# Side work between attention tiles: layer 2 on VectorE in pieces of three tiles, layer 3 with its first batch in halves

## The chip, the cores and the metric

The kernel runs on one core of one Trainium2 chip. A core has TensorE (PE, matmul and transpose), VectorE (DVE), ScalarE (ACT), GpSimd (POOL) and SyncE (SP), each with a queue of its own that it works through in order; they meet at semaphores. The metric is the time of one launch in microseconds, as the median over repeated runs.

## The reference, cut to what matters

Four batches of 746 rows of 128 numbers go through a first stage and then four layers. Each layer is an attention and a feed-forward part, both on normed rows and both added to `h`:

```python
h = h + _L2_attn_ref(_layernorm(h, axis=-1), ...)   # differential attention: two softmaxes, one subtracted
h = h + _L2_ffn_ref(_layernorm(h, axis=-1), ...)    # 16 experts, the best two of each row
h = h + _L3_attn_ref(_layernorm(h, axis=-1), L3_attn_W_qk, L3_attn_W_v, L3_attn_b_v)
h = h + _L3_ffn_ref(_layernorm(h, axis=-1), ...)    # 10 experts, the best two, and a shared branch
```

The attention of layer 3 is causal:

```python
scores = jnp.einsum('bid,de,bje->bij', x, W_qk, x) * scale + (j - i) * SLOPE
attn = jax.nn.softmax(jnp.where(j > i, -jnp.inf, scores), axis=-1)
v = jnp.einsum('bjd,ed->bje', x, W_v) + b_v
return jnp.einsum('bij,bje->bie', attn, v)
```

## The kernel before, in words

The 746 rows of a batch are padded to 768 and lie in SBUF as NT = 6 tiles of 128 rows, so there are NTT = 24 tiles. `h` holds the running sum, `xn` the normed rows, `xT` the normed rows transposed. Three pairs of PSUM buffers (rings) carry everything: `wide` (scores), `turn` (transposes and projections, one ring for each half of a batch) and `accs` (outputs).

**A step of an attention loop.** Both attentions run a software pipeline over the 24 tiles (`for s in range(NTT + 3)` or `+ 4`). In step s TensorE writes the scores of tile s into `wide`, VectorE takes the row maximum (L2430 in layer 2, twice; L2475 in layer 3), ScalarE the exponential from PSUM with the row sum. In layer 2 VectorE then subtracts the two softmaxes of tile s-1 (L2440, L2441, L2444: a reciprocal, a factor and `d2`). TensorE transposes the probabilities of tile s-2 through `turn` (L536), ScalarE copies them back, TensorE multiplies by the values of tile s-3 into `accs`, and VectorE adds that to `h` (L2452, L2489). The scores of the next step stand behind all of this in TensorE's queue. In layer 3 tile t of a batch has only t + 1 tiles of keys, so its steps grow from t = 0 to t = 5.

**Side work.** Between these steps the engines prepare the next batch (`"A2"`, `"A3"`) and finish the one before for the feed-forward part (`"F2"`, `"F3"`). For a batch that is: add the gathered results of the experts of the layer before (`combine`, L2296, only where such results are due: in layer 2 for batches 0 and 1), statistics of its six tiles (`tile_stats` L1869, `variances` L1879 and L1881), the reciprocal root on GpSimd (`rsqrt`, L1323), the rows `xn` (`norm_result`, L1887), transposes into `xT` (`norm_turn`, L486), and then the projections: queries, keys and values in layer 2 (`project2`), queries `uT3` and values `v3` in layer 3 (`project3`). For `"F2"` also the logits of the router, which TensorE leaves in `turn[0]` and VectorE copies out (L1905) and searches (L1909, L1916). The table `STREAM` and `side_jobs` say in which step each phase stands: statistics, rows, turn, logits, index. On VectorE, statistics and rows stand at the end of a step, behind the addition to `h`; the logits and, in layer 2, the queries of the next batch (`queries2`, L2419) stand right behind the maxima. Before the first step of a stage, batch 0 is normed and projected as a whole.

**GpSimd's queue.** In layer 3 it fetches the experts' results from DRAM, one indirect DMA per tile and choice (`gather_results`, L1315: 12 for a batch, 48 in all), and in the same queue stand the reciprocal roots, the addition of a bias to `h` (`shift`, L1333) and three subtractions for the shared branch (`shared_inputs`, L1399 to L1401).

In the text, "step 9" is s = 9; scores(9) belongs to batch 1, tile t = 3. Batch b has the steps 6b to 6b + 5.

Of the kernel before, what the change touches and what calls it, by code (L numbers as in the profile page):

```python
# [60 lines left out]


# [32 lines left out]
STREAM = {"A1": ((9, 10, 11), (1, 2, 4)), "A2": ((3, 4, 6, 7, 8), (0, 1, 2)), "A3": ((4, 5, 7), (2, 3, 4))}  # L95
# [47 lines left out]
def build(nc, a, xs_dram, ys_dram, out):  # L143
    ctx = ExitStack()
    with ctx:
# [305 lines left out]
        def _(pe):  # L451
# [28 lines left out]
            def norm_turn(stage, b):  # L480

                for half in range(2):
                    pe.wait_ge(xn_ready, 2 * norm_count(stage, b) - 1 + half)
# [520 lines left out]
            def project3(b, what):  # L1004
                if what == 0:
                    turned("A3", b)
                for half in range(2):
                    opened(turn[half])
                    if what == 0:
                        ins = mm(turn[half].t[:, 0:HALF], W["wqk3"][:, :], xs(b, half * HALF, HALF))  # L1010
                    else:
                        for j in range(3):
                            ins = mm(turn[half].t[:, j * P:(j + 1) * P], xs(b, (3 * half + j) * P, P), W["wv3"][:, :])
                    filled(turn[half], ins, ("A3" + "uv"[what], b, half))

            def scores3(b, t):
                if t == 0:
                    for half in range(2):
                        moved("A3u", b, half)
# [10 lines left out]
            def values3(b, t):  # L1030
                if t == 0:
                    for half in range(2):
                        moved("A3v", b, half)
# [8 lines left out]
            norm_turn("A3", 0)  # L1042
            for what in range(2):
                project3(0, what)
            pe.wait_ge(consts_ready, 5)
            for s in range(NTT + 3):
                if s < NTT:
                    scores3(*divmod(s, NT))
                if s % NT == NT - 1 and s < NTT - NT:
                    project3(s // NT + 1, 0)  # L1050
                if s % NT == 0 and 0 < s < NTT:
                    project3(s // NT, 1)
                side_turns("A3", s)
# [4 lines left out]
                if s >= 3:  # L1058
                    values3(*divmod(s - 3, NT))

# [79 lines left out]
        def _(sp):  # L1140
# [30 lines left out]
            def tokens_out(i, b):  # L1171

                sp.wait_ge(xn_ready, 2 * norm_count(f"F{i}", b))
# [55 lines left out]
        def _(pl):  # L1229
# [80 lines left out]
            def gather_results(m, b, halves=(0, 1)):  # L1310

                for i in halves:
                    for k in range(m.k):
                        for g in half_tiles(m, b, i):
                            pl.indirect_dma_start(yg[:, k + 2 - m.k, g, :], None, ys_dram[0:m.blocks * P, :],  # L1315
                                                  bass.IndirectOffsetOnAxis(ap=pos_i[:, k, g:g + 1].bitcast(U32), axis=0),
                                                  bounds_check=m.blocks * P - 1, oob_is_err=False)\
                              .then_inc(yg_in[m.name, b, i], 16)

            def rsqrt():  # L1320
                rn[0] += 1
                pl.wait_ge(var_ready, rn[0])
                pl.tensor_tensor(rstd[:, :], ve[:, :], nhalf[:, :], ALU.pow).then_inc(rstd_ready, 1)  # L1323

            def shift(layer, b):

                pl.wait_ge(xn_ready, 2 * norm_count(f"A{layer}", b))
                if layer == 1:
                    pl.wait_ge(*free_of["bpo1",])
                if layer == 2:  # L1330
# [3 lines left out]
                                 ALU.add).then_inc(shifted, 1)  # L1334

            def norms(layer):
# [6 lines left out]
                if layer:  # L1343
                    results_out(m)
                    gather_results(m, 0)
                if layer == 3:
                    gather_results(m, 1, (0,))
# [11 lines left out]
                for what, b in NORMS:  # L1359
                    if what[1] == str(layer):  # L1360
                        if (what, b) == ("F3", B - 1):
                            continue
                        rsqrt()
                        if (what, b) == ("F3", 1):
                            shared_inputs(0)
                        if layer == 3 and what[0] == "A" and b + 1 < B:
                            gather_results(m, b + 1, (1,))
# [4 lines left out]
                        if layer == 3 and what[0] == "A" and b + 2 < B:  # L1372
                            gather_results(m, b + 2, (0,))
# [79 lines left out]
        def _(act):  # L1453
# [9 lines left out]
            def norm_turn(stage, b):  # L1463
                for half in range(2):
# [185 lines left out]
            def project2(b, what):  # L1650
                for half in range(2):
                    if what == 1:
# [5 lines left out]

            norm_turn("A2", 0)
            for what in range(1, 3):  # L1660
# [28 lines left out]
            def project3(b, what):  # L1689
                for half in range(2):  # L1690
                    if what == 0:
                        evac(turn[half], ("A3u", b, half), uT3[:, b % 2, half * HALF:(half + 1) * HALF], turn[half].t[:, 0:HALF],
                             scale=P ** -0.5)
                    else:
                        evac(turn[half], ("A3v", b, half), flat(v3[:, b % 2, 3 * half:3 * half + 3, :]), turn[half].t[:, 0:HALF])
# [6 lines left out]
            norm_turn("A3", 0)  # L1702
# [990 lines left out]
```

## Time and profile before

| | us |
|---|---|
| median of 3 runs | 1734.11 (1728.97 to 1737.76) |
| the profiled execution | 1731.37 |
| its span in the trace | 1729.6 |
| attention of layer 2, first scores to last addition | 902.96 to 1045.44 |
| attention of layer 3, end of the stage before to last addition | 1225.43 to 1344.87 |

The whole span is TensorE 81% busy, VectorE 64%, ScalarE 45%, GpSimd 27%. The profile is of one execution; each row of a timeline gives a start in us from the start of the span, the time taken, and in brackets how long the engine had been idle and who ended that. The two attentions that the change touches take 262 us of 1729.6, 15%.

### The profile page before, as it was taken

To read this page: it belongs to the slowest core of one execution; us is meant where nothing else is said; L and a number is where in the kernel's file an instruction comes from. 1 tells how busy PE (TensorE), PEld (TensorE's weight loads), DVE (VectorE), ACT (ScalarE), POOL (GpSimd) and SP (SyncE) were. 2 spreads that over 40 slices of the span, in tenths; PEclk is the share of its full clock that TensorE was granted. 3 is DMA by queue.
4 is the path that set the end of the run, shared out by engine and by line. 5 is a ranking of instruction groups with operands and counts; after the bars stand their busy time and mean duration, and the time that the engine had idled before them with its cause. 6 is when DMAs were issued, how large, how long until landed. Compare 5 with 4: busy or idle time off the path is not lost.

```text
span 1729.6 us, 40608 instructions
## 1 busy us (share of the span) xinstructions
PE 1398.0 (81%) x15056; PEld 1009.6 (58%) x15056; DVE 1109.7 (64%) x2932; ACT 774.0 (45%) x1991; POOL 464.2 (27%) x458
## 2 busy tenths in 40 slices
PE   3899999989974958894947883699389778899896
PEld 2455555555553946673935562699267435688754
DVE  3698988989865426665437876555367143478757
ACT  1555555555521525561315551365145222478711
POOL 4000000000002542200751100355573024434274
PEclk8899999999995979896978996699699889999998
DMA  5324232323304210222215001123114000012221
GB/s 89 88 52 94 69 81 57 94 58 83 73 23 132 69 34 11 56 106 74 63 32 183 10 19 47 38 70 70 45 42 144 19 1 1 20 49 60 48 56 52
DMA packets 99474, 104.27 MB, mean 60 GB/s; under 512 B 18390, under 2 KB 77063, under 8 KB 98773
## 3 DMA queue, kind: packets, MB, share of 16 engines
q1 hardware_dynamic: 89365, 81.36, 17.9%
q0 software_dynamic: 9920, 20.34, 5.1%
q8 instruction: 126, 2.06, 0.5%
q14 instruction: 63, 0.52, 0.1%
HBM read 52.26 MB, written 18.31 MB: 41 GB/s over the span
## 4 chain that ended last, share of the span: by engine, by line
PE 60%; DVE 19%; issue 8%; ACT 6%; POOL 4%; DMA 2%; SPq 1%; ACTq 0%; POOLq 0%; DVEq 0%
PE wide L478 28%; PE accs L478 14%; PE turn L478 12%; POOL shared L1315 3%; ACT shared L1459 3%; DVE shared L2011 2%; DVE attn_w L2036 2%; ACT shared L1798 2%; DVE shared L2239 1%; PE turn L486 1%; DVE xn L1887 1%; PE turn L536 1%; DVE st L1869 1%; DVE nm L2430 1%; PE turn L746 1%
## 5 line engine op out<-in xcount | busy, mean ns | idle before, releaser
L478 PE MATMUL wide<-shared 128*128 128x128 f32 (+2 forms) x3104 | 431.6, 360 | 33.7 <-ACT shared L1459 20.2
L478 PEld LDWEIGHTS wide<-shared 128*128 128x128 f32 (+2 forms) x3104 | 273.0, 180 | 131.3 <-issue 72.6
L478 PE MATMUL accs<-shared 128*128 (+6 forms) x2762 | 274.0, 265 | 59.2 <-DVE shared L2188 47.2
L478 PEld LDWEIGHTS accs<-shared 128*128 128x128 f32 (+2 forms) x2762 | 250.3, 171 | 71.0 <-issue 43.4
L1298 POOL DMA_INDIRECT shared<-xs,idx x172 | 177.0, 1029 | 284.3 <-PE turn L746 150.8
L1459 ACT ACTIVATE shared<-wide,attn_w 128x746 f32<-128x746 f32 x192 | 169.4, 882 | 187.0 <-DVE attn_w L2036 186.8
L1323 POOL TENSOR_TENSOR rstd<-ve,nhalf 128x6 f32<-128x6 f32 x35 | 46.9, 1341 | 727.8 <-DVE ve L1881 715.6
L2036 DVE TENSOR_REDUCE attn_w<-wide 128x1 f32<-128x746 f32 x192 | 177.3, 924 | 59.7 <-PE wide L478 58.3
L1459 ACT ACTIVATE shared<-wide,shared 128x128 f32<-128x128 f32 x564 | 158.0, 376 | 104.2 <-PE wide L478 70.7
L2011 DVE STREAM_TRANSPOSE shared<-shared 128x768 f32<-128x768 f32 x192 | 185.5, 966 | 0.0
L1315 POOL DMA_INDIRECT shared<-ys,pos_i x138 | 142.3, 1031 | 92.6 <-issue 39.2
L1459 ACT ACTIVATE shared<-turn 128x384 f32<-128x384 f32 (+4 forms) x218 | 95.9, 460 | 49.7 <-PE turn L478 26.3
L486 PE MATMUL turn<-ident,xn 128*128 128x128 f32 x180 | 34.2, 326 | 99.4 <-issue 51.9
L486 PEld LDWEIGHTS turn<-ident,xn 128*128 128x128 f32 x180 | 23.3, 163 | 112.7 <-issue 70.7
L2224 DVE COPY shared<-shared 128x512 f32 x116 | 50.4, 435 | 59.0 <-issue 49.0
L1459 ACT ACTIVATE xT<-turn 128x384 f32<-128x384 f32 (+1 forms) x60 | 27.4, 482 | 124.6 <-PE turn L486 124.1
L478 PE MATMUL turn<-shared,w_sh 32*64 32x192 f32 x1536 | 74.6, 331 | 6.7 <-DVE h L1971 5.3
L2239 DVE TENSOR_SCALAR shared<-wide,shared 128x128 f32<-128x128 f32 x224 | 63.1, 344 | 25.8 <-ACT shared L1798 24.1
L1459 ACT ACTIVATE shared<-wide,nm 128x746 f32<-128x746 f32 (+3 forms) x72 | 57.0, 796 | 43.0 <-DVE nm L2430 33.0
L478 PEld LDWEIGHTS turn<-shared,w_sh 32*64 32x64 f32 x1536 | 57.0, 133 | 30.2 <-issue 25.6
L478 PE MATMUL accs<-shared,w_sh 32*64 32x192 f32 x1536 | 74.4, 332 | 0.0
L478 PE MATMUL accs<-shared,attn_w 32*64 32x192 f32 x1536 | 73.8, 328 | 0.4 <-issue 0.4
(318 smaller groups left out, 2406.2 us busy)
## 6 DMA issues: line engine op xcount, KB each, us to landing
attn_w<-attn_w SPq DMA_DIRECT2D x128, 96.0 KB, 2.1
w_sh<-attn_w SPq DMA_DIRECT2D x128, 96.0 KB, 2.1
ys<-shared SPq DMA_DIRECT2D x172, 64.0 KB, 1.5
shared<-in_L2w SPq DMA_DIRECT2D x32, 256.0 KB, 5.3
shared<-shared SPq DMA_DIRECT2D x30, 192.0 KB, 3.0
xs<-xn SPq DMA_DIRECT2D x14, 384.0 KB, 2.8
shared<-in_L3w SPq DMA_DIRECT2D x20, 256.0 KB, 5.7
shared<-in_L0w SPq DMA_DIRECT2D x16, 256.0 KB, 5.6
```

Source lines behind the costliest of these rows:

```text
L478: return pe.matmul(o, l, r, start=start, stop=stop)
L486: ins = pe.transpose(turn[half].t[:, j * P:(j + 1) * P], xn[:, b * NT + 3 * half + j, :], ident[:, :])
L536: ins = pe.transpose(turn[half].t[:, (j - 3 * half) * P:(j - 3 * half + 1) * P], src[:, j * P:(j + 1) * P], ident[:, :])
L1298: pl.indirect_dma_start(xg[:, j % XG, :], None, xs_dram, bass.IndirectOffsetOnAxis(ap=idx[:, j:j + 1].bitcast(U32), axis=0), bounds_check= ...
L1315: pl.indirect_dma_start(yg[:, k + 2 - m.k, g, :], None, ys_dram[0:m.blocks * P, :], bass.IndirectOffsetOnAxis(ap=pos_i[:, k, g:g + 1].bitc ...
L1323: pl.tensor_tensor(rstd[:, :], ve[:, :], nhalf[:, :], ALU.pow).then_inc(rstd_ready, 1)
L1459: ins = act.activation(dst, src, func, **kw)
L1798: ins = act.activation(e3[:, j % 2, c, :], wide[j % 2].t[:, 0, c * P:(c + 1) * P], ACT.Exp, bias=bias[:, c, j:j + 1])
L2011: dve.transpose(pT0[:, n % 2, r % 2, r // 2, :], p0[:, g % 2, :]).then_inc(turned0, 1)
L2036: dve.tensor_reduce(nm0[:, n % 2, r:r + 1], wide[g % 2].t[:, :, 0:SC], AX.XY, ALU.max, negate=True).then_inc(max_ready, 1)
L2224: dve.tensor_copy(w1c[:, s % 2, :], w[:, bass.ds(e, 1), 0:4 * P].rearrange("p a c -> p (a c)"))\
L2239: ins = dve.tensor_scalar(r3[:, c, :], wide[j % 2].t[:, 0, c * P:(c + 1) * P], biasm[:, c, j:j + 1], -1.0, ALU.add, ALU.max)
```

## The change

- **Layer 2, VectorE.** The side work stands between `d2` and the addition to `h`, and in pieces: statistics of three tiles, the other three with the variance a step later, rows of three tiles in each of two steps. The logits of `"F2"` are copied and searched there too, the indices a step later. TensorE's places (`STREAM["A2"]`) stay.
- **Layer 2, queries.** ScalarE copies the projected queries out of PSUM (scale 0.25, bias scaled once before) instead of VectorE.
- **Layer 3, first batch.** Adding, statistics, reciprocal root, rows, transposes and projections of batch 0 go by halves; the steps 0 to 2 start on the first half. ScalarE runs one exponential on a single column first.
- **Layer 3, other batches.** A table `side3` takes the place of `STREAM["A3"]`. For batch q, with m = 6(q-1): first half added in step m+1 (before m), second half in m+3 (before m+1), statistics in m+3 (before m+2), rows in m+4 (before m+3), the turn in m+4 as before. All of it stands ahead of the addition to `h`. For `"F3"` the steps stay.
- **Layer 3, GpSimd.** The gathers go tile by tile (`norms3`); `shared_inputs(0)` stands behind the root of `("F3", 2)`, not of `("F3", 1)`.

```diff
+def side2(s):
+    jobs = []
+    for q in range(B - 1):
+        m = NT * (q + 1)
+        jobs += [("stats", "F2", q, (0,), m + 3), ("stats", "F2", q, (1,), m + 4), ("variance", "F2", q, (), m + 4),
+                 ("rows", "F2", q, (0,), m + 5), ("rows", "F2", q, (1,), m + 6),
+                 ("maxima", "F2", q, (), m + 9), ("indices", "F2", q, (), min(m + 10, NTT + 3))]
...
+def side3(s):
+    jobs = [("u", "A3", 0, (0,), 0), ("v", "A3", 0, (0,), 1),
+            ("add", "A3", 0, (1,), 1), ("stats", "A3", 0, (1,), 1), ("rows", "A3", 0, (1,), 2), ("late turn", "A3", 0, (1,), 2),
+            ("u", "A3", 0, (1,), 3), ("v", "A3", 0, (1,), 3),
+            ("add", "A3", 1, (0,), 3), ("add", "A3", 1, (1,), 5), ("stats", "A3", 1, (0, 1), 5), ("rows", "A3", 1, (0, 1), 5),
+            ("late turn", "A3", 1, (0, 1), 5), ("u", "A3", 1, (0, 1), 6), ("v", "A3", 1, (0, 1), 6)]
+    for q in range(2, B):
+        m = NT * (q - 1)
+        jobs += [("add", "A3", q, (0,), m + 1), ("add", "A3", q, (1,), m + 3), ("stats", "A3", q, (0, 1), m + 3),
+                 ("rows", "A3", q, (0, 1), m + 4), ("turn", "A3", q, (0, 1), m + 4),
+                 ("u", "A3", q, (0, 1), m + 5), ("v", "A3", q, (0, 1), m + 6)]
+    for q in range(B - 1):
+        m = NT * (q + 1)
+        jobs += [("stats", "F3", q, (0, 1), m + 4), ("rows", "F3", q, (0, 1), m + 5), ("turn", "F3", q, (0, 1), m + 7)]
...
-STREAM = {"A1": ((9, 10, 11), (1, 2, 4)), "A2": ((3, 4, 6, 7, 8), (0, 1, 2)), "A3": ((4, 5, 7), (2, 3, 4))}
+STREAM = {"A1": ((9, 10, 11), (1, 2, 4)), "A2": ((3, 4, 6, 7, 8), (0, 1, 2))}
...
+            def norms3(m):
...
+                gather(0, 0, 1, 2, 3)
+                rsqrt(slice(0, 3))
+                gather(0, 4, 5)
+                gather(1, 0, 1)
+                rsqrt(slice(3, NT))
+                gather(1, 2)
+                shift(3, 0)
+                gather(1, 3, 4, 5)
+                gather(2, 0, 1)
+                rsqrt()
...
+                for q in range(2, B):
+                    gather(q + 1, 0, 1)
+                    rsqrt()
+                    gather(q + 1, 2)
+                    rsqrt()
+                    shift(3, q)
+                    gather(q + 1, 3, 4, 5)
+                rsqrt()
+                shared_inputs(0)
...
+                    if what == 0:
+                        evac(turn[half], ("A2q", b, half), qk2[:, b % 2, 0, half * HALF:(half + 1) * HALF],
+                             turn[half].t[:, 0:HALF], ACT.Identity, bias=W["bqk2"][:, 0:1], scale=0.25)
...
-                if s and (s - 1) % NT == 3 and s <= NTT - NT:
-                    queries2((s - 1) // NT + 1)
-                if s:
-                    side_norms("A2", s - 1, (4,))
                 if 1 <= s < NTT + 1:
...
+                side2_norms(s)
                 if 3 <= s < NTT + 3:
...
-                side_norms("A2", s, (0, 1))
```

**VectorE, layer 2, the end of step 15 and step 16.** `nm` are maxima, `lg`, `m8` and `i8` the logits and their maxima and indices, `h<-accs` the addition to `h`. Before:

```order
L2430 TENSOR_REDUCE nm<-wide1 128x1 [waits wide1_full]
L1905 COPY lg<-turn0 128x96 [waits turn0_full]
L1909 MAX m8<-lg 128x8 [waits turn0_free]
...
L1916 MAX_INDEX i8<-m8,lg 128x8 [waits v_step]
...
L2440 RECIPROCAL rs2<-ssum 128x2 [waits wide1_free,wide0_free]
...
L2444 SCALAR_TENSOR_TENSOR shared<-shared,rs 128x746 [waits v_step]
L2452 SCALAR_TENSOR_TENSOR h<-accs0,rs2,h 128x128 [waits shifted,accs0_full]
...
L1869 BN_STATS st<-h 128x6 x5
...
L1881 TENSOR_SCALAR ve<-mv 128x6 [waits v_step]
L2430 TENSOR_REDUCE nm<-wide0 128x1 [waits wide0_full]
...
L2419 TENSOR_SCALAR shared<-turn0,w_bqk2 128x384 [waits turn0_full]
```

And after the change:

```order
L2537 TENSOR_REDUCE nm<-wide1 128x1 [waits wide1_full]
L2543 RECIPROCAL rs2<-ssum 128x2 [waits wide1_free,wide0_free]
...
L2547 SCALAR_TENSOR_TENSOR shared<-shared,rs 128x746 [waits v_step]
L1998 COPY lg<-turn0 128x96 [waits turn0_full]
L2002 MAX m8<-lg 128x8 [waits turn0_free]
...
L1961 BN_STATS st<-h 128x6 x2
L2556 SCALAR_TENSOR_TENSOR h<-accs0,rs2,h 128x128 [waits shifted,accs0_full]
L2537 TENSOR_REDUCE nm<-wide0 128x1 [waits wide0_full]
...
L2543 RECIPROCAL rs2<-ssum 128x2 [waits wide1_free,wide0_free]
...
L2009 MAX_INDEX i8<-m8,lg 128x8 x5
...
L1974 TENSOR_SCALAR ve<-mv 128x6 [waits v_step]
```

The next maximum has only the addition to `h` ahead of it now; the copy of the logits has the reciprocal and `d2` ahead of it, and the queries are gone from this queue.

**VectorE, layer 3, steps 7 to 9.** `h<-shared,gw,h` is the addition of gathered results. Before, from the first row of step 7 on:

```order
L2475 TENSOR_REDUCE nm<-wide1 128x1 [waits wide1_full]
...
L2296 SCALAR_TENSOR_TENSOR h<-shared,gw,h 128x128 [waits yg_in_L2_2_1,v_step]
...
L2489 SCALAR_TENSOR_TENSOR h<-accs0,rs3,h 128x128 [waits accs0_full,combined]
L2475 TENSOR_REDUCE nm<-wide0 128x1 [waits wide0_full]
...
L1869 BN_STATS st<-h 128x6 [waits v_step]
...
L1881 TENSOR_SCALAR ve<-mv 128x6 [waits v_step]
L2489 SCALAR_TENSOR_TENSOR h<-accs1,rs3,h 128x128 [waits accs1_full]
L2475 TENSOR_REDUCE nm<-wide1 128x1 [waits wide1_full]
...
L1887 TENSOR_SCALAR xn<-h,mv,rstd 128x128 [waits rstd_ready,v_step]
```

And after, from the first row of step 8 to the rows in step 10:

```order
L2596 TENSOR_REDUCE nm<-wide0 128x1 [waits wide0_full]
...
L2608 SCALAR_TENSOR_TENSOR h<-accs1,rs3,h 128x128 [waits accs1_full,v_step]
L2596 TENSOR_REDUCE nm<-wide1 128x1 [waits wide1_full]
...
L2389 SCALAR_TENSOR_TENSOR h<-shared,gw,h 128x128 [waits yg_in_L2_2_1,v_step]
...
L1961 BN_STATS st<-h 128x6 [waits combined]
...
L1974 TENSOR_SCALAR ve<-mv 128x6 [waits v_step]
L2608 SCALAR_TENSOR_TENSOR h<-accs0,rs3,h 128x128 [waits shifted,accs0_full]
L2596 TENSOR_REDUCE nm<-wide0 128x1 [waits wide0_full]
...
L1980 TENSOR_SCALAR xn<-h,mv,rstd 128x128 [waits rstd_ready,v_step]
```

The second addition has moved from step 7 to step 9, the statistics behind it from step 8 to step 9, the rows from step 9 to step 10.

**GpSimd, start of layer 3.** `DMA shared<-ys,pos_i` is a gather. Before:

```order
L1315 DMA shared<-ys,pos_i 128x128 x17
L1323 TENSOR_TENSOR rstd<-ve,nhalf 128x6 [waits var_ready]
L1315 DMA shared<-ys,pos_i 128x128 x6
L1333 TENSOR_TENSOR h<-h,w_bv3 128x768 [waits xn_ready]
L1315 DMA shared<-ys,pos_i 128x128 x6
L1323 TENSOR_TENSOR rstd<-ve,nhalf 128x6 [waits var_ready]
```

After:

```order
L1373 DMA shared<-ys,pos_i 128x128 x7
L1381 TENSOR_TENSOR rstd<-ve,nhalf 128x3 [waits var_ready]
L1373 DMA shared<-ys,pos_i 128x128 x8
L1381 TENSOR_TENSOR rstd<-ve,nhalf 128x3 [waits var_ready]
L1373 DMA shared<-ys,pos_i 128x128 x2
L1391 TENSOR_TENSOR h<-h,w_bv3 128x768 [waits xn_ready]
L1373 DMA shared<-ys,pos_i 128x128 x10
L1381 TENSOR_TENSOR rstd<-ve,nhalf 128x6 [waits var_ready]
```

The first root waits behind 8 gathers instead of 18 (the first gather of each stands in a row of its own that isn't shown). The last gather of batch 1 now has two roots and the bias ahead of it, before it had one root.

## Rows read from the trace of the kernel before

**Rows 1.** The page's part 4: the chain that ended last, by engine.
```profile
PE 60%; DVE 19%; issue 8%; ACT 6%; POOL 4%; DMA 2%; SPq 1%; ACTq 0%; POOLq 0%; DVEq 0%
```

**Rows 2.** Stretches (busy us per engine, instructions, granted clock, DMA): layer 2, layer 3's start, step 4.
```profile
960.00:990.00 30.00, 27.46 (x185) 19.59 (x186) 24.68 (x80) 19.50 (x46) 3.14 (x2) 1.00 0.05 14
1226.00:1250.00 24.00, 0.00 (x0) 0.00 (x0) 5.33 (x25) 0.00 (x0) 18.52 (x19) 0.53 0.18 47
1270.00:1275.00 5.00, 4.21 (x17) 3.07 (x18) 2.70 (x10) 2.23 (x5) 3.85 (x4) 0.68 0.15 39
```

**Rows 3.** Timeline, layer 2, steps 10 to 12.
```profile
955.96 1.53 PE L478 MATMUL wide<-shared 64*128 64x373 f32 x8
...
958.24 1.77 DVE L2430 TENSOR_REDUCE nm<-wide 128x1 f32<-128x746 f32 x2
...
960.68 0.98 PE L536 MATMUL turn<-ident,shared 128*128 128x128 f32 x6 [1.71 <-DVE shared L2419]
...
962.94 1.53 PE L478 MATMUL wide<-shared 64*128 64x373 f32 x8
...
965.34 1.23 ACT L1459 ACTIVATE shared<-turn,w_bqk 128x384 f32<-128x384 f32 x2 [3.15 <-PE turn L478]
...
968.44 1.53 PE L478 MATMUL wide<-shared 64*128 64x373 f32 x8
```

**Rows 4.** Timeline, layer 2, step 21: logits of batch 1.
```profile
1022.14 0.25 DVE L1905 COPY lg<-turn 128x96 f32<-128x96 f32 x1
...
1022.53 1.48 PE L536 MATMUL turn<-ident,shared 128*128 128x128 f32 x6 [1.65 <-DVE lg L1905]
...
1024.33 1.00 DVE L2444 SCALAR_TENSOR_TENSOR shared<-shared,rs 128x746 f32<-128x746 f32 x1
```

**Rows 5.** Timeline, GpSimd, layer 3: first and 18th gather, first root.
```profile
1226.27 0.99 POOL L1315 DMA_INDIRECT shared<-ys,pos_i  x1 [15.29 <-DVE nm L2464]
...
1248.38 1.00 POOL L1315 DMA_INDIRECT shared<-ys,pos_i  x1 [0.30 <-issue]
1249.40 1.36 POOL L1323 TENSOR_TENSOR rstd<-ve,nhalf 128x6 f32<-128x6 f32 x1
```

**Rows 6.** Timeline, layer 3's start: second half added, first scores, table load.
```profile
1243.21 1.66 DVE L2296 SCALAR_TENSOR_TENSOR h<-shared,gw,h 128x128 f32<-128x128 f32 x6 [6.21 <-DMA shared<-ys,pos_i]
...
1258.70 0.27 PE L478 MATMUL wide<-wmask,ident 128*128 128x128 bf16 x2
...
1259.41 1.28 ACT L1459 ACT_TABLE_LOAD   x1
```

**Rows 7.** Timeline, layer 3: turn of batch 1 in step 4; scores(6).
```profile
1270.57 0.55 PE L486 MATMUL turn<-ident,xn 128*128 128x128 f32 x3 [3.24 <-DVE xn L1887]
...
1279.05 0.28 PE L478 MATMUL wide<-wmask,ident 128*128 128x128 bf16 x2
```

**Rows 8.** Timeline, layer 3: scores(8), statistics, scores(9), rows, scores(11), scores(12).
```profile
1285.11 0.49 PE L478 MATMUL wide<-wmask,ident 128*128 128x384 bf16 x2
...
1286.95 1.26 DVE L1869 BATCH_NORM_STATS2 st<-h 128x6 f32<-128x128 f32 x6
...
1287.53 0.38 PE L478 MATMUL wide<-wmask,ident 128*128 128x256 bf16 x2
...
1290.50 1.63 DVE L1887 TENSOR_SCALAR xn<-h,mv,rstd 128x128 f32<-128x128 f32 x6 [0.62 <-POOL rstd L1323]
...
1293.44 0.49 PE L478 MATMUL wide<-wmask,ident 128*128 128x384 bf16 x2
...
1298.25 0.28 PE L478 MATMUL wide<-wmask,ident 128*128 128x128 bf16 x2
```

**Rows 9.** Timeline, VectorE, layer 3: rows of `("F3", 0)`.
```profile
1301.47 1.63 DVE L1887 TENSOR_SCALAR xn<-h,mv,rstd 128x128 f32<-128x128 f32 x6 [4.86 <-POOL rstd L1323]
```

**Rows 10.** Timeline, layer 3: `shared_inputs(0)` on GpSimd and the rows of `("F3", 1)`.
```profile
1318.51 1.45 POOL L1399 TENSOR_TENSOR attn_w<-xT 128x754 f32<-128x754 f32 x1
1318.65 4.96 DVE L1887 TENSOR_SCALAR xn<-h,mv,rstd 128x128 f32<-128x128 f32 x6
```

More of the change, by code:

```diff
@@ L1030, in values3 @@
             def values3(b, t):
-                if t == 0:
-                    for half in range(2):
-                        moved("A3v", b, half)
+                if t % 3 == 0:
+                    moved("A3v", b, t // 3)
                 moved("T3", b, t, 0)
@@ L1059, in _ @@
                     values3(*divmod(s - 3, NT))
+                for what, stage, q, halves in side3(s):
+                    if what == "late turn":
+                        norm_turn(stage, q, halves)
             pe.wait_ge(loaded["mix3"], n_loads["mix3"])
@@ L1344, in norms @@
                     results_out(m)
+                if layer == 3:
+                    norms3(m)
+                    return
+                if layer:
                     gather_results(m, 0)
[L1346 to L1347 removed]
                 if layer == 1:
@@ L1461, in evac, with norm_turn @@
                     ins.then_inc(ring.free, 1)
-            def norm_turn(stage, b):
-                for half in range(2):
+            def norm_turn(stage, b, halves=(0, 1)):
+                for half in halves:
                     n = HALF if half == 0 else T - HALF
@@ L1657, in project2 @@
                              turn[half].t[:, 0:HALF])
+            from_max()
             norm_turn("A2", 0)
-            for what in range(1, 3):
+            for what in range(3):
                 project2(0, what)
@@ L1688, in _, with queries3, keys3 @@
             act.wait_ge(stage_done, 7)
[L1689 to L1695, printed above, removed]
+            def queries3(b, halves):
+                for half in halves:
+                    evac(turn[half], ("A3u", b, half), uT3[:, b % 2, half * HALF:(half + 1) * HALF], turn[half].t[:, 0:HALF],
+                         scale=P ** -0.5)
+            def keys3(b, halves):
+                for half in halves:
+                    evac(turn[1 - half], ("A3v", b, half), flat(v3[:, b % 2, 3 * half:3 * half + 3, :]),
+                         turn[1 - half].t[:, 0:HALF])
             def probs_turned3(b, t, half):
@@ L1720, in _ @@
                     probs_turned3(*divmod(s - 2, NT), 1)
+                for what, stage, q, halves in side3(s):
+                    if what == "late turn":
+                        norm_turn(stage, q, halves)
             act.wait_ge(loaded["mix3"], n_loads["mix3"])
@@ L2414, in _, with side2_norms @@
             dve.tensor_scalar(bvo[0:1, :], accs[1].t[0:1, 0:P], lamv[0:1, 2:3], None, ALU.mult).then_inc(accs[1].free, 1)
-            def queries2(b):
-                for half in range(2):
-                    see("A2q", b, half)
-                    dve.tensor_scalar(qk2[:, b % 2, 0, half * HALF:(half + 1) * HALF], turn[half].t[:, 0:HALF],
-                                      W["bqk2"][:, 0:1], 0.25, ALU.add, ALU.mult).then_inc(turn[half].free, 1)
+            dve.tensor_scalar(W["bqk2"][:, 0:1], W["bqk2"][:, 0:1], 0.25, None, ALU.mult).then_inc(max_ready, 1)
+            def side2_norms(s):
+                for what, stage, q, halves in side2(s):
+                    if what == "add":
+                        combine_before("A2", q)
+                    if what == "stats":
+                        if stage == "F2" and halves == (0,):
+                            for name, t in last_adds["2"]:
+                                moved(name, q, t)
+                        tile_stats(q, range(3 * halves[0], 3 * halves[0] + 3), h)
+                    if what == "variance":
+                        variances()
+                    if what == "rows":
+                        norm_result(q, range(3 * halves[0], 3 * halves[0] + 3), halves == (0,))
+                    if what == "maxima":
+                        logits_max(stage, q)
+                    if what == "indices":
+                        settle()
+                        logits_index(stage, q)
             combine_before("A2", 0)
             norm(0)
-            queries2(0)
             for s in range(NTT + 4):
```

156 lines of the change are left out of this document (95 added, 61 removed).

## The prediction

> **What bounds the kernel now.** I read the chain of waits by engine first: TensorE holds 60% of it and VectorE 19% [rows 1], so time is won where TensorE is kept waiting by another engine. The table of stretches shows the two kinds of place. In the middle of layer 2's attention TensorE is busy 27.5 us of 30 at full clock, with VectorE at 24.7 [rows 2]: only about 8% is left there. At layer 3's start it does nothing for 24 us. What fills a step of either layer, and which of its waits reach TensorE, the timeline must say.
>
> **Layer 2, what goes.** A step is judged from scores to scores. Step 10 lasts 962.94 - 955.96 = 6.98 us: statistics stand ahead of the maxima, which start at 958.24, and then the queries' copy is on VectorE, so that TensorE stands 1.71 us for `turn` [rows 3]. Step 11 is the same step with the keys' projection, which ScalarE copies in 1.23 us, and lasts 5.50 [rows 3]. With the copy on ScalarE and nothing ahead of the maximum a query step should become a key step. ScalarE's exponential then waits behind that copy, and that price is inside the 5.50. Three steps are of this kind (4, 10, 16): 6.3, 7.0 and 7.5 us by the same timeline, the shown one being the middle, so 20.7 - 16.5 = -4.2. In three more (7, 8, 13) a whole set of statistics or rows delays the maxima without a query: by 0.3 to 0.7 each, -1.5. The pieces go into VectorE's wait for the output ahead of its addition to `h`, which costs nothing while a step is 5.4 long: of step 10's maxima, 1.77, `d2`, 1.00 [rows 3, 4], two small operations and a statistics piece (half of 1.26 [rows 8], plus the variance, about 1.3 together) comes some 5.
>
> **Layer 2, what comes.** The logits' copy moved behind the reciprocal and `d2`. TensorE's next transposes wait for exactly that copy: 1.65 us idle in step 21, where the copy ends at 1022.39 and they start at 1022.53 [rows 4]. The copy now has `d2`, 1.00 us [rows 4], and two one-column operations ahead (about 0.4, an estimate): +1.4, in steps 15 and 21, +2.8. The most that can hide is all of it, if TensorE had slack there; the row shows none. At the tail, steps 22 to 25 carry indices, statistics and both rows pieces with no projection to hide them: the last maximum +0.3, and the second half of the rows stands behind the last `d2`, ahead of the transposes of the rows in TensorE's queue: +1.0 (half of 1.63 [rows 8] and a hand-over). Layer 2: -4.2 - 1.5 + 2.8 + 1.3 = **-1.6 us**, between -5.7 (everything added hides) and +1.5 (steps 15 and 21 put TensorE's clock down once more, see below).
>
> **Layer 3, the start.** GpSimd issues a gather every 1.30 us: (1248.38 - 1226.27)/17 [rows 5]. Half a batch is 6, so the first half is on VectorE at about 1235.3 (the second, after 12, is at 1243.21 [rows 6]). The root waits for 8 gathers, not 18, and scores(0) comes near 1244.5 instead of 1258.70 [rows 6], the table load of 1.28 aside. That is 14 us earlier, but not the gain. Steps 0 to 5 need batch 1 by their end, and its last gather is now later: 24 gathers of 1.30, two roots of 1.36 [rows 5], the bias (about 1.8, on GpSimd in the same timeline) and 2.0 of idling ahead of the first root give 1226.27 + 37.7, near 1264, landed at 1265.7. Then come, in order: adding half a batch, 1.66 [rows 6]; statistics to rows, 1290.50 - 1286.95 = 3.55 [rows 8] less the 0.62 waited is 2.9, and the rest from rows to scores(6), which at half clock took 1258.70 - 1250.8 for the first batch less its value projection, near 6. Scores(6) falls near 1276.5 against 1279.05 [rows 7]: **-2.5**. Bounds: -4 (full clock), 0.
>
> **Layer 3, the steady batches.** This is the largest term. Before, statistics stand in step 8, at 1286.95, 1.84 behind scores(8); scores(11) starts at 1293.44, 6.49 after them, over root, rows (VectorE waits 0.62 for the root, TensorE in turn for the rows), turn, transposes and values [rows 8]. That is one chain with no slack. Now the statistics stand in step 9 behind the maximum and behind the second addition: about 2.3 after scores(9) (1.84 with a wider tile, an estimate), plus 1.66 [rows 6], so 4.0, and scores(11) 6.5 later: 10.5 after scores(9), where it was 1293.44 - 1287.53 = 5.91 [rows 8]. +4.6 less 0.2 for the emptier step 8: **+4.4 for batch 2, and +4.4 for batch 3** (steps 15 to 17, same pattern). Behind the waiting turn in TensorE's queue stand transposes, values and scores(11); everybody waits for these. Bounds: 0, if the turn waits for something else anyway, and +6.
>
> TensorE then stands about 5 us in steps 10 and 16. After 3.24 us of standing in step 4 [rows 7] its next stretch, 1270 to 1275, had a granted clock of 0.68 of full speed [rows 2], between the levels of 1.2 and 2.4 GHz; of the 4.21 us in which it was busy there, 4.21 x (1 - 0.68) = 1.3 would have been saved at full clock, and with the weight loads I put the loss at 1.3 to 1.7. The two new waits start from fuller stretches, so I take a little less, 1.2 for each, **+2.4**, bounds 0 and +4. The page TensorE: Matmul & The Clock Gate of the Trainium skill (Part 1, What's actually happening) says that an idle array falls to 1.2 GHz, half its clock, and is raised only after sustained work; by that rule each wait costs the full loss, and the trace of step 4 agrees.
>
> **Layer 3, what is recovered.** VectorE stood 4.86 us for the root of `("F3", 0)`, which stood behind six gathers [rows 9]. Now only one tile's two gathers are ahead of it. The late maximum of step 12 reached scores(14) by about **-1.7** (batch 2's first two steps took 1.7 more than their work; bounds 0 and -4.9).
>
> **Layer 3, the end.** `shared_inputs(0)` slowed the rows of `("F3", 1)`: 4.96 us instead of 1.63 [rows 9, 10], beside three subtractions of 1.45 on GpSimd. That was in step 17, where TensorE had other work; now it meets the rows of `("F3", 2)` in step 23, and the last turn, transposes and two values stand behind these rows: 3.3 longer, of which TensorE has 0.7 to give, **+2.6** (bounds 0, +3.3). The rule for this is in SBUF — State Buffer of the Trainium skill, Who interferes with whom: VectorE in a two-port mode and GpSimd hold their common port pair for a whole instruction and the other stops. By it the two still meet, since one root releases both; the row agrees.
>
> Layer 3: -2.5 + 4.4 + 4.4 + 2.4 - 1.7 + 2.6 = **+9.6**.
>
> **Sum.** -1.6 + 9.6 = +8.0. On the profiled execution, 1731.37 (its span 1729.6), that is 1739.4. The median shown is 2.7 above that execution, so I predict 1734.1 + 8.0 = **1742**. It is 0.46% over, just inside the 0.5% (8.7 us) that I take as the least that a measurement of this kernel can tell from no change.
>
> **Rivals.** *A deeper loss (the clock decides).* TensorE falls to its lower level in each new wait: steps 10 and 16 of layer 3, and steps 15 and 21 of layer 2, where it stands 1.65 + 1.4 = 3.1. Each then costs up to 1.7 more than in a fast stretch. From 8.0: +1.0 for layer 3, +3.1 for layer 2, and the start's gain at its bound of 0, +2.5: +14.6, **1749**. For it: step 4. Against: half of the waits are short.
> *GpSimd is the true bound of layer 3 (faster).* Place: the root of batch 2 in step 9 and 10. If it is the gathers' queue that sets the pace, VectorE's statistics have slack in steps 9 and 15, and the terms 4.4 + 4.4 + 2.4 vanish while the shorter queue gives all of the 4.86 and a start of -4: 8.0 - 11.2 - 3.2 - 1.5 = -7.9, and with the copies of the logits hidden too, -10.7: **1724**. It decides where the 48 issues, 62 us, fill the time from 1226 to the last turn. For it: the waits for the root [rows 5, 9]. Against: the root waited 0.62 only in step 9, right behind the statistics.
> *Half of it.* The gathers of batch 1 arrive earlier than I reckon, or the moved addition finds VectorE's idle time: the steady term is 2 per batch. 8.0 - 4.8 - 1.2 = +2: **1736**.
> *The change doesn't do what it says* (queries still late): then the -4.2 is lost, +12, 1746; I count it with the deeper loss.
>
> **How the numbers follow.** My forecast 0.44 (1735 to 1749), the deeper loss 0.20, half of it 0.18, GpSimd the bound 0.18. Slower by over 0.5% (above 1742.8): 0.21 of the forecast, nearly all of the deeper loss, 0.40. Faster by over 0.5% (below 1725.4): most of the last case and a little of the others, 0.17. Within: 0.43. The range takes in the faster case and most of the deeper loss: 1724 to 1753.
>
> **What would show it.** In the profile after: queries copied by ScalarE and steps 4, 10, 16 of layer 2 near 5.5 us; the transposes behind the logits' copy waiting 1.9 and 3.1 us; scores(0) of layer 3 near 1244 minus 1.6, scores(6) near 1275; from scores(9) to scores(11) 10.5 us and the first turn of step 10 released by VectorE's rows after about 5 us of waiting; no wait for the root of `("F3", 0)`; rows of about 4.9 us in step 23. If scores(9) to scores(11) takes under 7 us, the forecast is wrong by its largest term.

## The result, and the profile after

The changed kernel took 1746.16 us (median of 5 runs, 1743.93 to 1748.39) beside 1732.89 before: 13.3 us or 0.79% slower, ratio 1.0079, 95% interval 1.0062 to 1.0096. The forecast was 1742, +8.0. The direction and the range held; the size was 5 us short. The profiled execution took 1746.16, its span 1744.4, where the span before was 1729.6: the two traces differ by 14.8 us.

I compare them piece by piece: from scores to scores, and in layer 3 from the first gather (before 1226.27, after 1225.03), so that what differs ahead of it by chance drops out. The first piece is the chain by engine of the page after, to be held against [rows 1]:

```profile
PE 61%; DVE 17%; issue 9%; ACT 6%; POOL 4%; DMA 1%; SPq 1%; DVEq 0%; POOLq 0%; ACTq 0%
```

It hardly moved, and it says nothing of the cause. The stretches of after do (busy us by engine, granted clock, DMA share, GB/s); the first two answer to [rows 2]:

```profile
960.00:990.00 30.00, 27.14 (x182) 18.74 (x180) 24.23 (x75) 18.67 (x44) 4.46 (x3) 1.00 0.05 14
1225.00:1250.00 25.00, 7.91 (x24) 4.96 (x24) 8.20 (x36) 3.34 (x10) 18.26 (x19) 0.54 0.17 43
1292.00:1299.00 7.00, 6.09 (x20) 4.26 (x21) 3.83 (x20) 2.23 (x5) 5.30 (x5) 0.51 0.07 20
1020.00:1024.00 4.00, 3.53 (x17) 3.56 (x18) 1.47 (x11) 0.98 (x2) 0.00 (x0) 0.50 0.02 4
```

TensorE now works 7.9 us of the 25 at layer 3's start, where it did nothing. But in two stretches it runs at its lower level, 1.2 GHz: in layer 3 from 1292 to 1299, in layer 2 from 1020 to 1024. Ahead of each it stood for VectorE. First layer 3, steps 9 to 11, in the timeline of after; the same steps before are [rows 8]:

```profile
1284.44 0.38 PE L527 MATMUL wide<-wmask,ident 128*128 128x256 bf16 x2
...
1286.74 1.67 DVE L2389 SCALAR_TENSOR_TENSOR h<-shared,gw,h 128x128 f32<-128x128 f32 x6
...
1288.44 1.26 DVE L1961 BATCH_NORM_STATS2 st<-h 128x6 f32<-128x128 f32 x6
...
1292.00 1.63 DVE L1980 TENSOR_SCALAR xn<-h,mv,rstd 128x128 f32<-128x128 f32 x6 [0.49 <-POOL rstd L1381]
...
1292.91 1.67 PE L535 MATMUL turn<-ident,xn 128*128 128x128 f32 x6 [4.95 <-DVE xn L1980]
...
1296.01 0.85 PE L527 MATMUL wide<-wmask,ident 128*128 128x384 bf16 x2
```

Scores(9) at 1284.44, the second half added behind its maximum, statistics at 1288.44, exactly the 4.0 of the forecast; then the turn waits 4.95 for the rows. Scores(11) come 11.57 after scores(9), where it was 5.91. Of the 7.57 from statistics to scores(11), 1.08 is more than the 6.49 before: the turn and what follows run at the lower level (1.67 us for six transposes, before 0.55 for three, twice).

In layer 2, steps 15 and 21 of after show the same wait for the logits' copy [rows 4] with two outcomes:

```profile
986.68 0.85 PE L585 MATMUL turn<-ident,shared 128*128 128x128 f32 x6 [1.81 <-DVE lg L1998]
987.37 1.50 PE L527 MATMUL accs<-shared 128*128 128x128 f32 x12
...
1020.07 0.25 DVE L1998 COPY lg<-turn 128x96 f32<-128x96 f32 x1
...
1020.47 1.51 PE L585 MATMUL turn<-ident,shared 128*128 128x128 f32 x6 [3.01 <-DVE lg L1998]
...
1021.78 2.77 PE L527 MATMUL accs<-shared 128*128 128x128 f32 x12
```

The waits forecast were 1.9 and 3.1. Behind 1.81 the twelve matmuls take 1.50, behind 3.01 they take 2.77. The kernel before was already slow in that place: in [rows 4] the six transposes behind the wait take 1.48, in step 15 of after 0.85. The forecast read the wait from that row and not the clock; `before_again` below comes back to it.

Three more places. At the end, in step 23, the rows of `("F3", 2)` now meet `shared_inputs(0)`, as those of `("F3", 1)` did [rows 10]:

```profile
1348.62 1.44 POOL L1481 TENSOR_TENSOR attn_w<-xT 128x754 f32<-128x754 f32 x1
1348.75 4.96 DVE L1980 TENSOR_SCALAR xn<-h,mv,rstd 128x128 f32<-128x128 f32 x6 [0.33 <-POOL rstd L1381]
...
1353.00 0.55 PE L535 MATMUL turn<-ident,xn 128*128 128x128 f32 x3 [2.06 <-DVE xn L1980]
```

In steps 6, 12 and 18 something stands for which the forecast had no term. Before, the value projection followed the scores at once; now it waits for ScalarE to empty a ring, and so do the transposes behind it (step 12):

```profile
1302.75 0.28 ACT L1541 ACTIVATE shared<-turn 128x128 f32<-128x128 f32 x1
...
1303.08 1.60 PE L527 MATMUL turn<-w_wv,xT 128*128 128x128 f32 x12 [0.20 <-ACT shared L1541]
...
1305.36 0.74 PE L585 MATMUL turn<-ident,shared 128*128 128x128 f32 x5 [0.67 <-ACT shared L1541]
```

From scores(12) to scores(13) it takes 4.50 us, before 3.64. And the root of `("F3", 0)` is no longer waited for: the rows that waited 4.86 [rows 9] start at 1300.71 with no wait.

### The profile page after: what moved, and what is told of

It reads as the page before. It is cut to its first block, busy times and chain, and to the rows that moved or that the text cites. A ratio compares the mean times of both kernels' runs of the same rounds, so it can differ in the third digit from the quotient of the medians.

```text
span 1744.4 us, 40608 instructions
## 1 busy us (share of the span) xinstructions
PE 1412.8 (81%) x15044; PEld 1020.9 (59%) x15056; DVE 1106.7 (63%) x2926; ACT 779.7 (45%) x2000; POOL 464.8 (27%) x459
## 4 chain that ended last, share of the span: by engine, by line
PE 61%; DVE 17%; issue 9%; ACT 6%; POOL 4%; DMA 1%; SPq 1%; DVEq 0%; POOLq 0%; ACTq 0%
PE wide L527 29%; PE accs L527 15%; PE turn L527 12%; POOL shared L1373 3%; ACT shared L1541 3%; DVE shared L2104 2%; DVE attn_w L2129 2%; ACT shared L1890 2%; PE turn L535 1%; DVE shared L2332 1%; PE turn L585 1%; DVE xn L1980 1%; DVE shared L2276 1%; POOL rstd L1381 1%; PE turn L795 1%
## 5 line engine op out<-in xcount | busy, mean ns | idle before, releaser
L1381 POOL TENSOR_TENSOR rstd<-ve,nhalf 128x6 f32<-128x6 f32 (+1 forms) x36 | 47.3, 1315 | 737.2 <-DVE ve L1974 725.0
L527 PE MATMUL turn<-shared,attn_w 32*64 32x192 f32 x1536 | 73.4, 327 | 0.5
```

Of the source, the lines that this page charges most:

```text
L527: return pe.matmul(o, l, r, start=start, stop=stop)
L1381: pl.tensor_tensor(rstd[:, part], ve[:, part], nhalf[:, part], ALU.pow).then_inc(rstd_ready, 1)
```

## The experiments

All are compared with the kernel before, which ran on the same chip beside them; its medians there were 1731.4 to 1731.9. A gain named below is the difference to the changed kernel's 1746.2, which did not run beside them, and the intervals reach some 2 to 4 us to each side: so the traces, not the medians, carry the small terms.

**Which half costs: `only2` and `only3`.** The first is the kernel before with layer 2's part of the diff alone (`side2`, the loop of layer 2 on VectorE, `project2` with the queries on ScalarE); the second is the changed kernel without that part.

> The kernel before with the change of layer 2's attention alone. Read from the two traces, from the end of the last result added ahead of layer 2 (888.5 before, 886.6 after) to the end of the last addition to h (1045.4, 1045.9): 2.4 us longer. Theory A (the parts are independent, the trace of after is typical): about +2.4 us, ratio 1.0014, steps 4, 10 and 16 at 5.5 us, steps 15 and 21 at 7.1 and 9.0, TensorE at half clock in step 3 and again at 1036. Theory B (the clock's dips in step 3 and in the tail are chance, and the forecast's working holds): -1.6 us, ratio 0.999, no half clock in step 3.

Measured: 1731.9, ratio 1.0000 (0.9989 to 1.0011). In its trace steps 4, 10 and 16 take 5.50, 5.50 and 5.51 us, step 15 7.12, step 21 9.01, the tail from scores(23) 16.1 (before 13.9), and step 3, at half clock, 7.38. The steps are those of theory A, the time is not: +2.4 lies outside the interval, which ends at +1.9. Theory B's time, -1.6, lies inside it, but its mark, no half clock in step 3, failed. The comparison behind theory A was at fault, as the next two runs show.

> The changed kernel with layer 2's attention as before, so layer 3's change alone. From the first gather to the last addition to h the traces give 118.6 us before and 134.5 after. Theory A: the whole loss is here, +15.9 less what chance gave between the stages, ratio 1.008 to 1.009, scores(9) to scores(11) 11.6 us, likewise scores(15) to scores(17). Theory B (layer 2's change feeds into layer 3, through the clock or the weights' transfers): less than 10 us, ratio under 1.006.

Measured: 1746.4, ratio 1.0084 (1.0071 to 1.0097), 14.7 us more than before, where the whole change cost 13.3: the loss is layer 3's. From first gather to last addition 133.5 us; from scores(9) to scores(11) 11.56. Theory A stands. But this kernel, with layer 2 as before, has half clock in step 3 (7.39 us, in the trace of before 4.79), and a step 21 of 5.76 where the trace of before had 7.40. So neither of these two differences is the change's.

> The kernel before once more, for a second trace. Theory A (the half clock in step 3 of layer 2 and at the beginning of step 21 comes and goes by itself, since only3, with the old layer 2, had the first and not the second): steps 3 and 21 of layer 2 differ from the first trace by up to 2.6 and 1.6 us, all other steps agree within 0.1 and layer 3 within 1 us in all. Rival (the changed program causes the fall in step 3, by its code's length or its layer 3's loads): step 3 takes 4.8 us again.

Measured, in one execution: step 3 7.24, step 21 5.76, the other steps within 0.25 (forecast 0.1) but for step 22 (5.70 for 5.24), layer 3 118.65 us from first gather to last addition (118.60 in the first trace). Theory A, the rival's 4.8 us did not come. The stretches of that second trace show the late rise of the clock:

```profile
920.00:925.00 5.00, 4.97 (x24) 3.50 (x21) 3.06 (x5) 2.58 (x6) 0.00 (x0) 0.55 1.12 331
925.00:930.00 5.00, 4.01 (x22) 2.27 (x21) 3.01 (x5) 2.56 (x8) 0.00 (x0) 1.00 1.13 342
```

and the first trace, the one I had forecast from, an early one:

```profile
920.00:925.00 5.00, 4.66 (x36) 3.37 (x33) 3.42 (x6) 3.34 (x8) 0.00 (x0) 1.00 1.12 331
```

Step 21 shows the same from the other side. Its transposes in this second trace, to be held against [rows 4]:

```profile
1024.48 0.85 PE L536 MATMUL turn<-ident,shared 128*128 128x128 f32 x6 [1.65 <-DVE lg L1905]
```

The same wait of 1.65, once with the lower clock behind it (step 21 7.40) and once without (5.76). Over all traces in which the logits' copy stands in its old place, the wait is 1.65 and the clock fell behind it in four of eight (`before`, `logits_first`, `best_try`, `best_shift`: step 21 6.4 to 7.4; the other four 5.76). Behind 3.01 it fell in all five.

Held against this second trace (143.56 us from scores(0) to the last addition), layer 2's change costs 144.21 - 143.56 = +0.7 us by the trace of `only2`, and the measurement, 0 within 1.9, agrees.

**The statistics: `stats_early`.**

```diff
...
-("add", "A3", q, (1,), m + 3), ("stats", "A3", q, (0, 1), m + 3), ("rows", "A3", q, (0, 1), m + 4)
+("add", "A3", q, (1,), m + 2), ("stats", "A3", q, (0, 1), m + 2), ("rows", "A3", q, (0, 1), m + 3)
```

> The changed kernel, for batches 2 and 3 of layer 3 the second half added and the statistics taken in step 8 (14) in place of 9 (15), the rows in step 9 (15) in place of 10 (16); GpSimd's list as it was. Theory A (VectorE's late statistics are the cause): statistics about 3 us earlier, scores(9) to scores(11) from 11.6 to about 8, twice, and no half clock behind it: -8 to -10 us, about 1737, ratio 1.003. Rival (GpSimd's queue paces it: the second half's last gather is issued at 1281.0 and the root stands behind four more gathers): VectorE waits for the DMA or the root instead, scores(9) to scores(11) stays above 10.5, at most -2 us, 1744.

Measured: 1735.6, ratio 1.0027 (1.0017 to 1.0038): 10.5 us less than the changed kernel. Its timeline:

```profile
1284.34 1.68 DVE L2389 SCALAR_TENSOR_TENSOR h<-shared,gw,h 128x128 f32<-128x128 f32 x6
...
1286.05 1.26 DVE L1961 BATCH_NORM_STATS2 st<-h 128x6 f32<-128x128 f32 x6
...
1290.52 0.55 PE L535 MATMUL turn<-ident,xn 128*128 128x128 f32 x3 [2.07 <-DVE xn L1980]
```

The added half waits for no gather, the turn waits 2.07 in place of 4.95, and scores(9) to scores(11) takes 7.62 us at full clock. GpSimd's queue was not the bound here. From first gather to last addition the trace is 10.4 us shorter than that of after (124.1 for 134.5), so one step in a table was worth two thirds of layer 3's 15.9.

**The end: `shared_late`.** `shared_inputs(0)` moves from behind the last root to behind the root of `("F3", 1)`.

> The changed kernel with shared_inputs(0) on GpSimd moved to right behind the root of F3,1, ahead of the shift of batch 3, as it stood before. Theory A (the port contention in step 23 is on the path): the rows of F3,2 take 1.63 us in place of 4.96, the turn behind them waits under 0.5 us, -3.3 to -3.9 us (with the half clock behind the wait), about 1742.5, ratio 1.006. Rival (it is moved, not removed: three subtractions of 1.45 us and slow rows of F3,1 now stand ahead of the shift of batch 3, whose addition to h VectorE waits for in step 21): 0 to -1 us.

Measured: 1742.9, ratio 1.0064 (1.0050 to 1.0078), -3.3. From scores(23) to the last addition 10.75 us in place of 14.61, as before the change. Theory A; nothing came back in step 17. The two intervals overlap, so it is the trace (-3.9) that shows this gain.

**The rings: `rings`.**

```diff
-opened(turn[1 - half])
+ring = turn[half] if b else turn[1 - half]
+opened(ring)
```

and the same in ScalarE's copy.

> The changed kernel, with the value projections of layer 3's batches 1 to 3 filling turn[0] and then turn[1], as before, in place of turn[1] and then turn[0]. In the trace of after scores(6) to scores(7) takes 4.53 us in place of 3.64, and so do scores(12) to scores(13) and scores(18) to scores(19): the projection waits for ScalarE's copy of the late probabilities out of turn[1], and the next transposes for the copy out of turn[0]. Theory A (the order of the two rings is the cause): 3.64 in all three, -2.6 us, about 1743.5. Rival (the wait comes from the halves of the queries or from ScalarE's load, and only its name would change): 4.5 stays, 0.

Measured: 1742.9, ratio 1.0068 (1.0046 to 1.0090), -3.3. Scores(6) to scores(7), (12) to (13) and (18) to (19) take 3.72, 3.65 and 3.66, 2.5 us less in all. Theory A. The trace is shorter by 1.3 more, between scores(11) and scores(12), where the lower clock behind the same wait of 4.94 lasted from 1292 to 1295.5 and not, as in after, to 1299. The reason for the ring term, in the order of the work: the late half of the probabilities of tile 5 sits in `turn[1]` until ScalarE's last copy of the step. Whoever fills `turn[1]` first waits for that copy, and the next transposes, which begin with `turn[0]`, wait for the copy made last.

**The logits: `logits_first`.** `logits_max` of layer 2 goes ahead of the reciprocal and `d2`.

> The changed kernel, in layer 2 with the logits' copy and maxima ahead of the reciprocal and of d2, as before. Theory A (the copy behind d2 holds the transposes, and the longer wait in step 21 is what puts the clock down behind it): step 15 from 7.12 to 5.76, step 21 from 9.01 to 5.8 with no half clock, and the tail from scores(23) 1.3 shorter if no half clock is left at 1036: -4.6 to -5.9 us, about 1741. Rival (the clock's fall at step 21 has another cause): -1.4 in each of the two steps, -2.8, about 1743.4, granted clock under 0.9 from 1020 to 1035.

Measured: 1740.0, ratio 1.0051 (1.0034 to 1.0068), -6.2, in runs that scatter more than the others (1734.9 to 1747.2; the profiled one is the longest). Its trace gives -3.8 from scores(0) to the last addition of layer 2: step 15 5.76, step 21 6.41, tail unchanged at 16.1. The granted clock from 1020 to 1035 was 0.89, the rival's mark. But `all_four` below has the same layer 2, and there theory A came whole: step 21 5.76, step 22 4.51, tail 15.2, -6.3 in all, at full clock. The same stretch in `logits_first` and in `all_four`:

```profile
1020.00:1035.00 15.00, 11.57 (x78) 8.96 (x76) 12.11 (x48) 6.29 (x15) 1.32 (x1) 0.89 0.01 2
...
1020.00:1035.00 15.00, 11.89 (x91) 9.72 (x91) 13.62 (x54) 7.50 (x19) 1.32 (x1) 1.00 0.01 2
```

So the copy's place is worth 3.8 us in one execution and 6.3 in another, by what the clock does behind a wait of 1.65; the median gain of 6.2 lies at the upper end.

**Can the idea be kept? `all_four`, `best_try`, `best_shift`, `held_shift`.** The first joins the four edits.

> All four repairs in one kernel: statistics of batches 2 and 3 a step earlier, shared_inputs(0) behind the root of F3,1, the rings in the old order, the logits' copy ahead of d2. If they add: 1746.2 - 10.5 - 3.3 - 2.6 - 4 = 1726, some 6 us under the kernel before, ratio 0.997. Rival (GpSimd's queue is the next bound of layer 3, so that what is won on TensorE is stood for the root or the gathers): 1730 to 1732, ratio 0.999 to 1.000, with VectorE waiting for DMA ahead of the added halves or for a root.

Measured: 1727.7, ratio 0.9986 (0.9965 to 1.0007). The sum of the single gains would be 23.3, the measured gain is 18.5. The rival's mark is there: in steps 8 and 14 the added half now waits for the gathers (0.89 and 0.69 us), and the rows of `("F3", 1)` take 5.47 us beside `shared_inputs(0)`, now with work behind them.

> As all_four, and: the last statistics and rows of layer 2 (F2, batch 2) a step earlier; batch 3's halves added in steps 12 and 13; GpSimd gathers the fourth tile of the next batch ahead of the second root and the last two behind the shift. Theory A: scores(15) to scores(17) from 7.6 to 5.9 us, layer 2's tail from 16.2 to 14, together -3 to -4 against all_four, 1722 to 1723. Rival (the gathers of batch 3 land too late for the additions in steps 12 and 13, and VectorE waits there with the next maxima behind it): no gain or 1 to 3 us lost against all_four.

Measured: 1725.6, ratio 0.9968 (0.9952 to 0.9984). Against `all_four` that is 2.1 less, and the intervals overlap. Both marks of theory A are in the trace: layer 2's tail is 14.0, scores(15) to scores(17) 5.92. But scores(9) to scores(11) takes 9.13: the half added in step 8 waited for its gathers, and the turn 3.17 us for the rows, with the lower clock behind it; and the rows of `("F3", 1)` take 6.47.

```profile
1278.45 1.67 DVE L2392 SCALAR_TENSOR_TENSOR h<-shared,gw,h 128x128 f32<-128x128 f32 x6 [1.15 <-DMA shared<-ys,pos_i]
...
1312.04 6.47 DVE L1983 TENSOR_SCALAR xn<-h,mv,rstd 128x128 f32<-128x128 f32 x6
```

> As best_try, with GpSimd's list changed at two places: the shift of batch 1 behind the last six gathers of batch 2 in place of ahead of them, and shared_inputs(0) behind the shift of batch 3 in place of ahead of it. In the trace of best_try the half added in step 8 waited 1.15 us for its gathers, scores(9) to scores(11) took 9.13 us with half clock behind it, and the rows of F3,1 took 6.47 us beside shared_inputs and the shift, so that scores(19) to scores(20) took 5.25. Theory A (GpSimd's list is what bounds these two places now): no wait for the DMA in step 8, scores(9) to scores(11) 7.6 to 8, rows of F3,1 about 3.4 us, scores(19) to scores(20) 3.6: -3 to -5 against best_try, 1721 to 1723, ratio 0.994 to 0.996. Rival (the shift of batch 1 now comes too late for the addition to h in step 9, and VectorE waits for it ahead of the next maximum): what is won in step 8 is lost in step 9, and at most 1.6 us are left, 1724, ratio 0.996 to 0.998.

Measured: 1724.6, ratio 0.9948 (0.9930 to 0.9966), the lowest of all and faster than both kernels; from `best_try` it can't be told. The ratio is the one that theory A forecast, but by luck, for its mechanism failed, as the trace shows:

```profile
1274.58 3.91 DVE L2392 SCALAR_TENSOR_TENSOR h<-shared,gw,h 128x128 f32<-128x128 f32 x6
...
1275.13 1.83 POOL L1393 TENSOR_TENSOR h<-h,w_bv 128x768 f32<-128x768 f32 x1
...
1312.71 1.81 POOL L1393 TENSOR_TENSOR h<-h,w_bv 128x768 f32<-128x768 f32 x1
...
1312.85 6.47 DVE L1983 TENSOR_SCALAR xn<-h,mv,rstd 128x128 f32<-128x128 f32 x6
```

In step 8 the gathers were in time, but the moved shift fell beside VectorE's first addition, which took 3.91 for 1.66, and scores(9) to scores(11) even grew to 10.5. The rows of `("F3", 1)` stayed at 6.47, since shift and `shared_inputs` together are as long in either order. That asked for a wait. The next kernel is `best_try` again, the shift of batch 1 in its old place, with this:

```diff
 if q == 3:
-    shared_inputs(0)
+    pl.wait_ge(xn_ready, rows_done("F3", 1, 1))
 shift(3, q)
+if q == 3:
+    shared_inputs(0)
```

> As best_try, but GpSimd waits for the rows of F3,1 before it shifts batch 3, and shared_inputs(0) comes behind that shift. In best_try and best_shift the rows of F3,1 took 6.47 us wherever these two stood behind the root. Theory A (VectorE's rows stand still as long as GpSimd works on data of its own beside them): rows of F3,1 1.63 us, the next addition 4.8 us earlier, scores(19) to scores(20) from 5.25 to 3.6: -1.6 against best_try, 1724. Rival (the rows are slow for another reason, the weights' transfer or the place in the pass): rows stay at 5 to 6.5 us and the end comes later by the wait, +0 to +2.

```profile
1313.92 1.63 DVE L1985 TENSOR_SCALAR xn<-h,mv,rstd 128x128 f32<-128x128 f32 x6
...
1315.62 1.81 POOL L1393 TENSOR_TENSOR h<-h,w_bv 128x768 f32<-128x768 f32 x1 [1.81 <-DVE xn L1985]
```

Theory A in the trace: rows 1.63, scores(19) to scores(20) 3.62, layer 3 118.2 us where `best_try` had 120.1. The time, 1726.1, ratio 0.9970 (0.9956 to 0.9985), doesn't show these 2 us: it can't be told from the other two.

## Why the prediction was right, and where it was short

| Term | forecast | measured in the trace |
|---|---|---|
| Layer 2, query steps 4, 10, 16 | -4.2 | -4.2 |
| steps 7, 8, 13 | -1.5 | -1.5 |
| logits' copy, steps 15 and 21 | +2.8 | +2.7 |
| lower clock in step 21 and the tail | 0 (left to a rival) | +1.9, +1.0 |
| tail | +1.3 | +1.3, less 0.5 in step 22 |
| Layer 3, scores(6) | -2.5 | -2.7 |
| steady batches | +4.4, +4.4 | +4.6, +4.6 |
| lower clock in them | +1.2, +1.2 | +2.6, +2.0 |
| step 13 to 14, no root | -1.7 | -1.5 |
| end | +2.6 | +3.9 |
| rings of the value projection | 0 | +2.6 |

Layer 2's rows are against the second trace of before; step 21 is split by taking its wait as in step 15 (1.36 longer) and giving the rest to the clock, the tail by `all_four`, where it took 15.2 at full clock. The terms add up to 16.8, where the forecast's add up to 8.0. The largest step, statistics in step 9 behind the second addition, came out at 4.00 us behind scores(9) as worked out, and `stats_early` confirmed it. The rival in which GpSimd paces layer 3 fell by the same run; it became true only after the repairs, in `all_four` and `best_try`. "Half of it" fell too: the steady term came whole, 4.6 per batch, and the 0.2 for the emptier step 8 did not come (2.42 us in both traces).

Three terms were mis-sized and one was missing.
- **The step "TensorE then stands about 5 us ... I take 1.2 for each"** was too small: behind the waits of 4.95 the changed kernel lost 2.6 and 2.0. The price came from step 4 of layer 3, where 0.68 was the mean of full clock and of 0.50, and the 0.50 lasted only from 1272 to 1275; in after the mean over 1292 to 1299 is 0.51. I had also shaved it because the stretches ahead were fuller, for which no row spoke. How long the lower clock lasts is not fixed by the wait: in `rings` the first of the two cost 1.3. The page TensorE: Matmul & The Clock Gate of the Trainium skill (Part 1, What's actually happening) says that an idle array falls to half its clock and has to work itself back up. The trace agrees: behind both waits of 4.95 the granted clock was 0.50.
- **The same price in layer 2** stood only in the rival "a deeper loss". It fell due in step 21 (3.01 of waiting) and not in step 15 (1.81), so what came lies between the forecast and that rival. The rival's own sum does not hold together either: it has 3.1 of standing in both steps, where the forecast has 1.9 in step 15, and its +3.1 for layer 2 is not two times its 1.7. (The low end of the range is 1734.1 - 10.7 = 1723.4 and not 1724, and no sum stands behind the 1753.)
- **The end** cost 3.9 for 2.6: the turn starts 2.2 us later, behind the rows, and what follows it takes 1.6 longer, for which the forecast had nothing. Part of that is the clock again (22 matmuls in 3.17 us in place of 2.62).
- **Missing:** the reversed rings, 2.6 us. The diff says `turn[1 - half]` in plain sight; I costed the value projection by its instructions, which are the same, and never asked who empties the ring that it fills.

The first trace of before had a half-clock stretch in step 21 and none in step 3, by chance, and I read steps from it as if each were typical. That moved no term of the forecast, but without `only3` the comparison of after with before would have put 2.5 us of step 3 down to the change.

The traces give 15.9 for layer 3 (the terms of the table 16.1). For layer 2 they give 0.7 against the second trace and 1.8 against the first. Between the two profiled executions this is 17.6, and 14.8 was the difference: the trace of after reaches layer 2 1.3 us earlier and takes 1.7 less from there to layer 3, where the clock came back earlier (granted 0.78 from 1100 to 1110, before 0.60); behind layer 3 the two differ by 0.2. The same 1.7 is missing in eight of the ten traces with the new layer 2 and in none of the three with the old; whether the change gives it is not shown. So it is partly luck that the median lies only 5 us from the forecast: its terms were short by 8.8.

## What to carry to other kernels

When work is handed out in pieces or moved a step, follow the chain that hangs on the last piece (addition, statistics, root, rows, turn): what fills the waits of one engine was already on time, and a step's delay there costs the step in full, plus the clock that the wait puts down. When a buffer's order is changed, ask who empties it last. And of two traces that differ, run the part that did not change again before it is explained.

## What the runs showed of the hardware

- Work of GpSimd on data of its own held VectorE's rows up for most of its length: 6 tiles took 1.63 us alone (`held_shift`), 4.96 beside three subtractions of 1.44, 6.47 beside these and a shift of 1.81; the additions to `h` in step 7 took 3.91 for 1.66 beside one shift. SBUF — State Buffer of the Trainium skill (Who interferes with whom) has the rule: the two engines share one port pair, which is an exclusive lock. Reordering GpSimd's list did nothing (6.47 in `best_try` and in `best_shift`), since one root releases both engines; a wait on GpSimd gave all of it back (1.63).
- In two executions of the kernel before, the granted clock rose from 0.5 to 1.0 at times some 8 us apart (14 and 22 us behind scores(0) of layer 2): 2.5 us more or less in one step. And the same wait has two outcomes: behind 1.65 us in step 21 the clock fell in four of eight traces. Behind 1.81 in step 15 of after it stayed at 1.00, behind 3.01 and 4.95 it fell to 0.50 each time.
